# Two cross-attention head groups in one turned tile, and an output projection of two products per token tile

## The edit

The outputs of the two groups of one loop turn are written side by side into one `normed` tile, the second one into the 16 columns of each 32 that held zeros. The turn back and the copy to `cT` run once for the pair, after the second group. `cT` has 8 tiles, `wox` 2 slices of 256 columns with no zeros and without the memset; its rows are loaded by eight transfers in place of four. The output projection makes each token tile from two products.

```diff
@@ -89,7 +89,7 @@
     xn, o = arena.at(o, (TILES, D))
     xT, o = arena.at(o, (KC, TOK))
     ctxn = xT.rearrange("p c t -> p (c t)").rearrange("p (t d) -> p t d", d=D)
-    cT, _ = arena.at(o_xn, (GROUPS, S))
+    cT, _ = arena.at(o_xn, (GROUPS // 2, S))
     ident, o = arena.at(o, (P,))
     ones, o = arena.at(o, (P,))
     eps, o = arena.at(o, (1,))
@@ -114,7 +114,7 @@
     wqk, o = arena.at(o_w, (3, KC, D))
     wo_s, o = arena.at(o, (KC, D))
     wx, o = arena.at(o, (3, KC, D))
-    wox, _ = arena.at(o_w, (4, D))
+    wox, _ = arena.at(o_w, (2, D))
     bqk_sb, o = arena.at(o, (2, KC))
     bo_bc, o = arena.at(o, (D,))
     ga_bc, o = arena.at(o, (D,))
@@ -441,7 +441,7 @@
             self.per = GROUPS // self.its
             self.block = 4 if self.selfa else 1
             self.halves = 2 * self.per * self.tiles
-            self.steps = 4 if self.selfa else 6
+            self.steps = 4 if self.selfa else 5
             self.dmas = (6 if self.selfa else 12) + shifted
 
         def s(self, name):
@@ -622,24 +622,26 @@
                     v.transpose(turned[:, b], PS[:, 6 + b, :]).then_inc(self.s("u_free"), 1)
                     v.wait_ge(self.s("u_free"), g + 3)
                     blocks = turned[:, b].rearrange("p (c e) -> p c e", e=32)
+                    done = it * (n * self.per) + (gl * n if self.selfa else gl * 4)
                     v.reciprocal(recip[:, b], blocks[:, :, HD]).then_inc(self.s("step"), 1)
                     v.tensor_reduce(low[:, ds(g, 1)], blocks[:, :, HD], AX.X, ALU.min).then_inc(self.s("step"), 1)
                     v.tensor_reduce(high[:, ds(g, 1)], turned[:, b], AX.X, ALU.max,
                                     apply_absolute_value=True).then_inc(self.s("step"), 1)
-                    v.wait_ge(self.s("step"), g * n + 3)
+                    v.wait_ge(self.s("step"), done + 3)
                     r = bc(recip[:, b].unsqueeze(2), (P, 16, HD))
                     if self.selfa:
 
                         dst = ctxn[:, ds(g, 1)].rearrange("p a (c e) -> p (a c) e", e=HD)
                         v.tensor_tensor(dst, blocks[:, :, 0:HD], r, ALU.mult).then_inc(self.s("step"), 1)
                     else:
-                        dst = normed[:, b].rearrange("p (c e) -> p c e", e=32)[:, :, 0:HD]
+                        dst = normed[:, 0].rearrange("p (c e) -> p c e", e=32)[:, :, HD * b:HD * b + HD]
                         v.tensor_tensor(dst, blocks[:, :, 0:HD], r, ALU.mult).then_inc(self.s("step"), 1)
-                        v.wait_ge(self.s("step"), g * n + 4)
-                        v.transpose(back[:, b], normed[:, b]).then_inc(self.s("step"), 1)
-                        v.wait_ge(self.s("step"), g * n + 5)
-                        v.tensor_copy(cT[:, ds(g, 1)].rearrange("p a n -> p (a n)"), back[:, b]) \
-                            .then_inc(self.s("step"), 1)
+                        if b == 1:
+                            v.wait_ge(self.s("step"), done + 4)
+                            v.transpose(back[:, 0], normed[:, 0]).then_inc(self.s("step"), 1)
+                            v.wait_ge(self.s("step"), done + 5)
+                            v.tensor_copy(cT[:, ds(it, 1)].rearrange("p a n -> p (a n)"), back[:, 0]) \
+                                .then_inc(self.s("step"), 1)
 
 
         def dve_check(self, v, n):
@@ -842,7 +844,7 @@
 
     def pe_values(pe, pair):
 
-        pe.wait_ge(sem("w_cross_in"), 16 * 5)
+        pe.wait_ge(sem("w_cross_in"), 16 * 9)
         for i in range(2 * XT):
             b, jt = i // XT, i % XT
             if jt == 0:
@@ -866,11 +868,11 @@
     def pool_cross_loads(pool):
 
         pool.dma_start(wx, w_cross.rearrange("w (c p) n -> p w c n", p=P)).then_inc(sem("w_cross_in"), 16)
-        pool.memset(wox, 0.0).then_inc(sem("constants"), 1)
-        pool.wait_ge(sem("constants"), 8)
-        wo_rows = wo_cross.rearrange("(a g d) n -> g d a n", g=4, d=HD)
+        wo_rows = wo_cross.rearrange("(a q g d) n -> q g d a n", a=2, q=2, g=4)
         for g in range(4):
-            pool.dma_start(wox[32 * g:32 * g + HD], wo_rows[g]).then_inc(sem("w_cross_in"), 16)
+            for q in range(2):
+                pool.dma_start(wox[32 * g + HD * q:32 * g + HD * q + HD], wo_rows[q, g]) \
+                    .then_inc(sem("w_cross_in"), 16)
         for b in range(B):
             if b == 2:
                 pool_out_self(pool)
@@ -890,9 +892,9 @@
             b = t // 4
             if t >= 4:
                 pe.wait_ge(sem("x2"), t - 3)
-            for hg in range(4):
-                mm = pe.matmul(PS[:, t % 4, 0:D], cT[:, 4 * b + hg, P * (t % 4):P * (t % 4) + P], wox[:, hg, :],
-                               start=hg == 0, stop=hg == 3)
+            for hp in range(2):
+                mm = pe.matmul(PS[:, t % 4, 0:D], cT[:, 2 * b + hp, P * (t % 4):P * (t % 4) + P], wox[:, hp, :],
+                               start=hp == 0, stop=hp == 1)
             mm.then_inc(sem("co_ps"), 1)
 
     def dve_out_cross(v, t):
```

## The computation

```python
qh = (q @ Wq.T).reshape(B, Lq, 16, 16).transpose(0, 2, 1, 3)      # B = 4, Lq = 512
kh = (k @ Wk.T).reshape(B, Lk, 16, 16).transpose(0, 2, 1, 3)      # Lk = 1601
vh = (v @ Wv.T).reshape(B, Lk, 16, 16).transpose(0, 2, 1, 3)
attn = softmax(einsum('bhqd,bhkd->bhqk', qh, kh) / sqrt(16))
out = einsum('bhqk,bhkd->bhqd', attn, vh)
return out.transpose(0, 2, 1, 3).reshape(B, Lq, 256) @ Wo.T
```

## Where the time went without the edit

| what | value |
|---|---|
| time, median of 3 runs (range) | 1140.48 us (1138.37 to 1144.01) |
| the profiled execution: its span in the trace, beside its own device time | 1136.1 us; its own time was not recorded, the lowest of the 3 runs is 1138.37 us |
| PE busy, share of the span | 982.0 us, 86% |
| ACT busy | 729.1 us, 64% |
| DVE busy | 381.4 us, 34% |
| POOL busy | 200.2 us, 18% |
| chain that ended last, products of the output projection (L894) | 4% |
| chain, weighing (L588) and scores (L572) | 21% and 20% |
| ACT exponentials (L604), 544 | 525.1 us, 1022 ns each, idle before them 30.6 us |

### Profiler output for the unedited kernel

The page is one execution under the profiler, slowest core; times in us unless marked ns, Lnnn a source line. Parts: engine busy times, 40 slices in busy tenths (PEclk is TensorE's granted clock), DMA queues, the critical chain, the costliest instruction groups (busy, mean ns, idle before and its releaser), DMA issues.

```text
span 1136.1 us, 17608 instructions
## 1 busy us (share of the span) xinstructions
PE 982.0 (86%) x5096; PEld 432.0 (38%) x5097; DVE 381.4 (34%) x871; ACT 729.1 (64%) x980; POOL 200.2 (18%) x219
## 2 busy tenths in 40 slices
PE   5891997795985978999999999999996896799994
PEld 3350221124743731222222222222224654588853
DVE  4832213224663141111111111111112675477743
ACT  3433996792344448999999999999991254333310
POOL 4300000022670110000000000000000047022365
PEclk9895998898997988999999999999998999799998
DMA  4599596944056376334344443333300472233234
GB/s 132 129 151 115 50 112 69 96 169 173 1 138 183 95 163 112 59 57 65 65 71 64 66 68 57 57 57 57 57 0 3 167 263 102 73 99 101 83 118 124
DMA packets 82706, 108.56 MB, mean 96 GB/s; under 512 B 9793, under 2 KB 69442, under 8 KB 82402
## 3 DMA queue, kind: packets, MB, share of 16 engines
q1 hardware_dynamic: 76242, 85.13, 40.6%
q0 software_dynamic: 6416, 22.87, 6.2%
HBM read 71.91 MB, written 36.05 MB: 95 GB/s over the span
## 4 chain that ended last, share of the span: by engine, by line
PE 55%; issue 15%; DMA 11%; DVE 7%; POOL 6%; ACT 3%; SPq 2%; POOLq 0%; ACTq 0%; DVEq 0%; PEldq 0%
PE psum L588 21%; PE psum L572 20%; DMA sb<-qk_self 6%; PE psum L854 4%; PE psum L309 4%; DMA k_cross<-sb 3%; PE psum L894 3%; POOL sb L1324 2%; POOL sb L960 2%; POOL x_slots L931 2%; SPq L490 2%; ACT sb L604 2%; DVE sb L348 1%; DVE sb L240 1%; PE psum L802 1%
## 5 line engine op out<-in xcount | busy, mean ns | idle before, releaser
L604 ACT ACTIVATE sb<-psum 128x1024 f32<-128x1024 f32 (+1 forms) x544 | 525.1, 1022 | 30.6 <-PE psum L572 24.5
L572 PE MATMUL psum<-sb,sb 96*128 96x512 bf16 (+1 forms) x1088 | 289.6, 388 | 32.5 <-DVE sb L430 23.8
L588 PE MATMUL psum<-sb,sb 128*32 128x512 f32 (+1 forms) x2176 | 293.2, 611 | 20.4 <-POOL sb L535 12.0
L572 PEld LDWEIGHTS psum<-sb,sb 96*128 96x128 bf16 (+1 forms) x1088 | 85.3, 99 | 328.5 <-ACT sb L604 223.1
L622 DVE STREAM_TRANSPOSE sb<-psum 128x512 f32<-128x512 f32 x32 | 22.9, 715 | 439.3 <-PE psum L588 439.3
L309 PE MATMUL psum<-sb,sb 128*128 (+2 forms) x224 | 94.0, 575 | 14.2 <-DVE sb L342 12.9
L588 PEld LDWEIGHTS psum<-sb,sb 128*32 128x32 f32 (+1 forms) x2176 | 43.1, 108 | 144.3 <-ACT sb L604 115.4
L1209 PE MATMUL psum<-sb,sb 128*128 x480 | 97.1, 351 | 0.9 <-DVE sb L1294 0.5
L1209 PEld LDWEIGHTS psum<-sb,sb 128*128 128x128 f32 x480 | 77.3, 192 | 13.8 <-issue 2.7
L537 POOL COPY sb<-sb 128x768 f32 x16 | 13.3, 830 | 378.9 <-DVE sb L622 378.9
L309 PEld LDWEIGHTS psum<-sb,sb 128*128 128x128 f32 x224 | 43.9, 201 | 62.3 <-issue 26.6
(11 more groups left out here) (139 smaller groups left out, 921.5 us busy)
## 6 DMA issues: line engine op xcount, KB each, us to landing
sb<-k_cross SPq DMA_DIRECT2D x90, 200.1 KB, 6.7
sb<-qk_self SPq DMA_DIRECT2D x54, 256.0 KB, 15.3
k_cross<-sb SPq DMA_DIRECT2D x48, 150.4 KB, 2.8
sb<-ctxT POOLq DMA_DIRECT2D x4, 1601.0 KB, 9.2
qk_self<-sb SPq DMA_DIRECT2D x32, 192.0 KB, 2.8
sb<-q_cross SPq DMA_DIRECT2D x90, 64.0 KB, 2.2
x_slots<-sb POOLq DMA_DIRECT2D x10, 512.0 KB, 7.0
sb<-x_slots SPq DMA_DIRECT2D x40, 128.0 KB, 2.0
```

Source lines behind the costliest of these rows:

```text
L572: mm = pe.matmul(PS[0:m, 2 * self.buffer(2 * lu + half) + gh % 2, :], self.k_tile(gl, gh, j), self.queries(gl, gh), start=True, stop=True)
L588: mm = pe.matmul(PS[32 * gh:32 * gh + 32, 6 + gl % 2, :], vg[0:m, gl % 2, j, gh, :], probs[0:m, lu % 2, gh, :], start=j == 0, stop=j == se ...
L604: a.activation(probs[0:m, lu % 2, 2 * half:2 * half + 2], PS[0:m, b0:b0 + 2, :], ACT.Exp, scale=SCALE).then_inc(self.s("exp"), 1)
```

## Timing with the edit

Faster: a run takes 0.87% less time than it did.

The changed kernel takes 1130.01 us at the median of 4 runs (1128.88 to 1130.91), against 1139.42 us for the kernel before over 4 runs (1137.5 to 1144.01). The ratio is 0.9913, with a 95% interval of 0.9890 to 0.9936: 0.9% faster, about 10 us, between 7 and 12.5.

The account below looks back on a forecast made before the run. The output projection, bound by TensorE's 128 matmuls (29.36 us), was to pass to VectorE once halved, its last sum ending at 883.4 instead of 894.9 us: 1140.5 - 11.5 = 1129.0 us, 8 times in 10 between 1124 and 1135.

Parts of the forecast that it names:

- the attention gives nothing: Cross-attention: the change only takes work from VectorE, which idles there during ScalarE's exponentials; nothing saved.
- the loads of Wo's rows cost nothing: Loads of Wo's rows: the added ones replace a memset, four issues took 2.07 us, weights wanted much later; counted zero.
- the stage passes from TensorE to VectorE: Output projection: TensorE holds it to the eighth sum, about 874.2 us, then two VectorE quarters of 4.6 us, ending 883.4.
- a clock that stays at half speed in the projection: Output projection: TensorE idling between products keeps tiles at 1.73 us, work behind some 7 us slower: 1147 us; given little.
- all of the 11.5 us passes to the end: Behind the projection: transposes, routing and expert loads start from its last sum, so the whole 11.5 us reaches the end.
- a danger of the changed kernel: Way to a slower kernel, 1147 us: half clock from idling between products, transposes and first shared-expert products some 7 us slower.

## Review

### Why the prediction was right

The change made the kernel about 10 us faster because the output projection behind the cross-attention was held by TensorE's products, and half of these are gone. From the first product to the last sum the stage took 29.82 us before and 18.39 us after, 11.4 us less, and everything that follows waits for that last sum. With four products per tile put back (two of them into a bank that nobody reads) and the rest of the change kept, the stage took 30.93 us and the kernel 1141.22 us, a ratio of 0.9999 to the kernel before (0.9972 to 1.0026): what the rest of the change is worth is lost in that interval, about 3 us either way.

Point by point:

- Predicted was 1129.0 us (1124 to 1135); measured were 1130.01 us, and 1129.05 us in a second set of runs. That the number was hit within 1.1 us is in part luck: its sum took 11.5 us from 1140.5 us, and the medians of the kernel before ran from 1139.4 to 1141.8 us.
- The prediction held that the attention gives nothing, since VectorE idles there. VectorE's idle time before its turn of the outputs rose from 439.3 to 453.5 us, ScalarE's exponentials stayed at 525.1 us, and the projection's first product started at 865.60 us against 865.11 us (in a second trace of each, 864.16 us against 865.35 us).
- It held that the loads of Wo's rows cost nothing. They issue for 4.02 us where a memset and 2.07 us of issues stood, about 0.7 us more until the context's loads; at the projection's start, by those same times, nothing of it shows.
- It held that the stage passes from TensorE to VectorE after the first eight tiles. Reckoned from the first product, the fourth sum was to end after 5.7 us, the eighth after 9.1 us and the last after 18.3 us; the trace has 5.90, 9.35 and 18.39 us. With the second of the two products left out of every tile, the stage took 16.30 us: halving TensorE's work once more gave 2 us where the first halving gave 11, so beyond the first tiles it is VectorE that holds the stage now.
- It gave little to a clock that stays at half speed in the projection because TensorE waits between products. In the projection the granted clock was 1.00 from 870 to 884 us, with TensorE busy for 11.66 of these 14 us; it was 0.50 from the first products up to 869 us, and the stage of before has that slow start too (3.50 us from its first product to the first sum).
- It held that all of the 11.5 us passes to the end. The first two traces seem to deny it: the spans differ by 7.6 us only. From start to end the differences are +0.5 us to the first product, -11.4 us in the stage, +2.8 us from the last sum to the first scaled token tile, and +0.6 us behind it. The 2.8 us are a stretch of half clock, in which the routing's 16 matmuls took 3.64 us and not 1.92 us. It looked like a price of the change, but it doesn't need the change: a second trace of the kernel before has the same stretch, with the same 3.64 us and 27.47 us for that way, against 27.63 us after the change. Against that trace the span is 10.6 us shorter. With four products per tile put back, the changed kernel has the stretch too.

What the prediction had wrong is the place of the half clock. It described slow transposes and products behind the projection only as part of a danger of the changed kernel, whose cause lay inside the stage, and it put nothing for them into the sum; apart from the slow start that both kernels have, the runs of the two showed half clock only behind the stage. How often each of them has it isn't shown (one traced execution of two before, two of two after), so it may still take something from the difference of the medians; between single traces it made 2.8 us. The ratio's interval (about 7 to 12.5 us, and 7.5 to 13.5 us in the second set) can't tell whether the full 11.4 us or a little less reached the end.

### What to carry to other kernels

A stage with two engines in turns gives back only down to the second engine's own pace: add up that engine's row per round (here VectorE's 4.5 us for four tiles, against TensorE's 6.9 us before and 3.5 us with half the products) before counting what a halved product is worth, and expect little from the next halving. Work taken from an engine that waits for another anyway, as VectorE did in the attention, counts for nothing. When two traces differ by less than the hoped-for gain, split both spans at marks that lie on the chain, and take a second trace of the kernel before as well as of the one after before blaming the change.

### What the runs showed of the hardware

- The granted clock of TensorE fell to half with no wait longer than 1.80 us ahead of it: after the change it fell during the last eight transposes, its waits between the last product and these were 1.80, 1.68 and 0.41 us, and it was busy for 3.06 of the 5 us from 884 to 889 us while the clock was still full. With seven unread products (3.35 us) put into the two longest of these waits the clock stayed full up to the routing's end in both traced executions, and the way from the last sum to the scaled tokens was 2.8 us shorter; the kernel's time doesn't show this gain clear of its noise (1127.87 and 1128.63 us against 1129.05 us).
- The same code had it or not: the routing's 16 matmuls took 1.92 us in one execution of the kernel before and 3.64 us in the other. What TensorE did ahead of it was all but the same: waits of 0.52, 1.68 and 0.41 us in the execution that kept the full clock, and of 0.51, 1.68 and 0.41 us in the one that lost it. So these traces give no rule by which the fall could be told beforehand.
- The same goes for the slow start of the projection. The stage with four products per tile took 29.82, 30.79 and 30.93 us, the one with two 18.20 to 19.39 us, and most of the difference lies in when the clock rises after the first product: with two products per tile the third sum started 4.43 and 4.61 us behind it in the executions of 18.20 and 18.39 us, and 5.48 and 5.53 us behind it in those of 19.26 and 19.39 us. Away from a change the granted clock stood at 0.50 or at 1.00: in the changed kernel's trace 0.50 from 865.7 to 869 us, 1.00 from 870 to 884 us and 0.50 again from 890 to 896 us. The Trainium skill, in "TensorE: Matmul & The Clock Gate", section "What's actually happening", states that the gate lets through half of the pulses or all of them; these traces agree.
